# Spreading chunk two's norm and route over expert steps, and moving chunk one's key products into the last steps

### What does this kernel compute?

```python
x = x + recurrence(layernorm(x))      # gates, scan over time, group norm, output product
x = x + ffn(layernorm(x))
x = x + attention(layernorm(x))
x = x + ffn(layernorm(x))

def ffn(xt):
    scores = softmax(xt @ gate_w.T); top_vals, idx = top_k(scores, 2)
    xs = xt[:, None, :] * weights[:, :, None]
    for e in range(8):
        h  = silu(xs @ w1[e].T + b1[e])
        x2 = h @ w2[e].T + b2[e]
        x3 = xs @ w3[e].T + b3[e]
        y  = y + sum(x2 * x3 * (idx == e))
    z = silu(xt @ sw1.T) * (xt @ sw2.T) @ sw3.T
    return y + z
# attention: Q and K are turned by position: K*cos + K_swapped*sin
```

### What was edited?

Ahead of the steps, chunk one's route on VectorE no longer stops for chunk two's group norm: it is issued with only one product of the shared expert between its pieces, and `a_normed(1)` comes behind it. On TensorE the gate transposes of chunk one come ahead of the shared expert's down product, chunk two's output product `a_out(1)` goes behind the first gate rows, 6 identity products are added ahead of `turn(2)`, and others are cut (9 to 4, 4 to 0). Chunk two's norm is spread over the slots -1, 0 and 1, its transposes move from slot 0 to 2, its logits from 1 to 3, its route over the slots 3 to 6, and its gate transposes from 5 to 6; the first gate row of chunk two is then issued behind slot 6's extra work. The 11 identity products ahead of `turn(3)` are gone and the 11 ahead of the gate transposes become 7. At the end of the steps chunk one's last norm starts one slot earlier (from slot 10), its transposes move from slot 14 to 13, and both key products go into slots 14 and 15, where VectorE evicts each with bias and angle in one operation; before, ScalarE added the bias and GpSimd multiplied the angle. The 33 identity products during chunk two's norm stay.

```diff
@@ -658,6 +658,8 @@
             w = CW[j]
             pe.wait_ge(S["h"], n + 1)
             pe.wait_ge(S["zx"], 1 if n <= E else 2 if n < 2 * E else 3)
+            if n == 1:
+                pe.wait_ge(S["ax"], NC)
             if n >= 2:
                 pe.wait_ge(S["prod"], n - 1)
             nc.tensor.matmul(X2B[n % 2][:, 0:w], WEXP[:, 2, e, :], HB[:, n % 2, 0:w], start=True, stop=True).then_inc(S["x2"], 1)
@@ -725,17 +727,19 @@
         def f_tensor_steps(pe, first, count, beside):
             end = first + count
             gate_rows(pe, first)
-            keep_warm(pe, BANK[7], WARM["inputs_2" if first else "inputs_0"])
+            keep_warm(pe, BANK[7] if first else BANK[6], WARM["inputs_2" if first else "inputs_0"])
             gate_rows(pe, first + 1)
             beside(first - 1)
             for n in range(first, end):
                 up_first(pe, n)
-                if n + 2 < end:
+                if n + 2 < end and n + 2 != E:
                     gate_rows(pe, n + 2)
                 up_third(pe, n)
                 if n > first:
                     down(pe, n - 1)
                 beside(n)
+                if n + 2 == E:
+                    gate_rows(pe, E)
             down(pe, end - 1)
 
         def f_scalar_steps(act, first, count, beside):
@@ -754,11 +758,13 @@
             gated(dve, first + 1)
             beside(first - 1)
             for n in range(first, end):
-                if n + 2 < end:
+                if n + 2 < end and n + 2 != E:
                     gated(dve, n + 2)
                 if n > first:
                     product(dve, n - 1)
                 beside(n)
+                if n + 2 == E:
+                    gated(dve, E)
             summed_last(dve, end - 2)
             product(dve, end - 1)
             summed_last(dve, end - 1)
@@ -781,7 +787,7 @@
                 pe.wait_ge(S["own"], PARTS - 1)
                 x, bank, at = XOF[:, :], Q_BANK[i], 3
             if w == 0 and i:
-                pe.wait_ge(S["kb"], 1)
+                pe.wait_ge(S["t"], 1)
             nc.tensor.matmul(bank, WB[:, at + i, :], x, start=True, stop=True).then_inc(S["use"], 1)
 
         def mark(q):
@@ -824,20 +830,13 @@
 
             bank = (K_BANK[w], KS_BANK[w])[i] if w < NC else Q_BANK[i]
             dve.wait_ge(S["use"], ANGLES * w + (i + 1 if w < NC else 2))
+            if w == 0 and i == 0:
+                dve.wait_ge(S["z"], NC)
             dve.wait_ge(S["ld_t"], 4 * 16)
             nc.vector.scalar_tensor_tensor(out=ROPE[w][i][:, 0:B_W[w]], in0=bank, scalar=col(BIAS[w][i]),
                                            in1=(SIN if i else COS)[:, w * C:w * C + B_W[w]], op0=ALU.add, op1=ALU.mult
                                            ).then_inc(S["t"], 1)
 
-
-        def b_bias(act, i):
-            act.wait_ge(S["use"], i + 1)
-            nc.scalar.activation(ROPE[0][i], (K_BANK[0], KS_BANK[0])[i], ACT.Identity, bias=col(BIAS[0][i])).then_inc(S["kb"], 1)
-
-        def b_angle_beside(pool, i):
-            pool.wait_ge(S["kb"], i + 1)
-            pool.wait_ge(S["ld_t"], 4 * 16)
-            nc.gpsimd.tensor_tensor(ROPE[0][i], ROPE[0][i], (SIN if i else COS)[:, 0:C], ALU.mult).then_inc(S["t0"], 1)
 
         def b_value_rows(dve, p):
             dve.wait_ge(S["vuse"], p + 1)
@@ -848,7 +847,7 @@
 
         def b_rotate(engine, ops, w):
             n = B_W[w]
-            engine.wait_ge(S["t" if w else "t0"], ANGLES * max(w, 1))
+            engine.wait_ge(S["t"], ANGLES * (w + 1))
             ops.tensor_tensor(ROPE[w][2][:, 0:n], ROPE[w][0][:, 0:n], ROPE[w][1][:, 0:n], ALU.add).then_inc(S[f"rot{w}"], 1)
 
         def b_first(act, w):
@@ -1101,7 +1100,7 @@
 
         block = ctx.enter_context(nc.Block())
 
-        WARM = {"x": 0, "mix": 0, "norm_2": 8, "route_0": 9, "gates_0": 4, "inputs_0": 4, "parts_3": 5, "norm_5": 33, "parts_5": 8,
+        WARM = {"x": 0, "mix": 0, "norm_2": 8, "route_0": 4, "gates_0": 0, "inputs_0": 4, "parts_3": 5, "norm_5": 33, "parts_5": 8,
                 "rows_first": 56, "sums": 2, "heads": 3, "turned": 3, "norm_6": 17, "parts_6": 4, "route_2": 12, "gates_2": 3, "inputs_2": 3, "hidden_2": 2}
 
         def nothing(n):
@@ -1165,8 +1164,6 @@
             nc.gpsimd.memset(VSUMS[:, :, :, DH:DH + 1], 1.0).then_inc(S["vsz"], 1)
             for n in range(NC * E):
                 summed(pool, n)
-            b_angle_beside(pool, 0)
-            b_angle_beside(pool, 1)
             for w in (0, 2):
                 b_rotate(pool, nc.gpsimd, w)
                 b_rest(pool, nc.gpsimd, w)
@@ -1215,22 +1212,20 @@
             f_gates(act, 0)
 
             def scalar_beside(n):
-                if n == 0:
+                if n == 2:
                     whole(act, 3, TURN_BANK[3])
-                if n == 2:
+                if n == 3:
                     f_exp(act, 1)
-                if n == 5:
+                if n == 6:
                     f_gates(act, 1)
                 if n == E - 1:
                     f_shared_gate(act, 1, 0)
                     f_shared_gate(act, 1, 1)
-                if n == E + 6:
+                if n == E + 5:
                     whole(act, 4, TURN_BANK[4])
 
             f_scalar_steps(act, 0, NC * E, scalar_beside)
-            b_bias(act, 0)
             pick_features(act)
-            b_bias(act, 1)
             nc.scalar.preload_act_table(ACT.Exp)
             b_first(act, 0)
             whole(act, 5, TURN_BANK[5])
@@ -1290,36 +1285,36 @@
             keep_warm(pe, GAB[1], 9)
             a_apart(pe, 1)
             pe.wait_ge(S["gates"], 5 * NC)
+            keep_warm(pe, TURN_BANK[2], 6)
             turn(pe, 2, TURN_BANK[2])
             a_variances(pe, 1)
-            a_bias(pe, 1)
             pe.wait_ge(S["ld_f"], 2 * 16)
             f_logits(pe, 0)
             pe.wait_ge(S["u"], NC)
             pe.wait_ge(S["ax"], 1)
             f_shared_up(pe, 0, 0)
+            a_bias(pe, 1)
+            f_shared_up(pe, 0, 1)
             a_spread(pe, 1)
-            f_shared_up(pe, 0, 1)
-            a_out(pe, 1)
+            keep_warm(pe, BANK[2], WARM["route_0"])
+            f_gate_turn(pe, 0)
             f_shared_down(pe, 0)
-            keep_warm(pe, BANK[6], WARM["route_0"])
-            f_gate_turn(pe, 0)
             keep_warm(pe, BANK[6], WARM["gates_0"])
             pe.wait_ge(S["sel"], 1)
             pe.wait_ge(S["b3l"], 1)
             pe.wait_ge(S["ld_e"], 16)
-            pe.wait_ge(S["ax"], NC)
 
             def keys_beside(n):
-                if n == 0:
+                if n == -1:
+                    a_out(pe, 1)
+                if n == 2:
                     pe.wait_ge(S["t1"], NC)
-                    keep_warm(pe, TURN_BANK[3], 11)
                     turn(pe, 3, TURN_BANK[3])
-                if n == 1:
+                if n == 3:
                     f_logits(pe, 1)
-                if n == 5:
+                if n == 6:
                     pe.wait_ge(S["ctr"], NC)
-                    keep_warm(pe, GTURNB[1], 11)
+                    keep_warm(pe, GTURNB[1], 7)
                     f_gate_turn(pe, 1)
                 if n == E - 1:
                     f_shared_up(pe, 1, 0)
@@ -1327,17 +1322,18 @@
                 if n == E + 1:
                     f_shared_down(pe, 1)
                     f_turn_sum(pe, 0)
-                if n == E + 6:
+                if n == E + 5:
                     pe.wait_ge(S["fx"], 1)
                     turn(pe, 4, TURN_BANK[4])
+                if n == E + 6:
+                    b_use(pe, 0, 0)
                 if n == E + 7:
-                    b_use(pe, 0, 0)
+                    b_use(pe, 0, 1)
 
             pe.wait_ge(S["ld_b"], 16)
             f_tensor_steps(pe, 0, NC * E, keys_beside)
             b_values(pe, 0)
             f_turn_sum(pe, 1)
-            b_use(pe, 0, 1)
             keep_warm(pe, BANK[6], WARM["norm_5"])
             pe.wait_ge(S["fx"], NC)
             turn(pe, 5, TURN_BANK[5])
@@ -1348,7 +1344,7 @@
                     b_use(pe, w, i)
             b_values(pe, 1)
             keep_warm(pe, BANK[0], WARM["rows_first"])
-            pe.wait_ge(S["t"], 4)
+            pe.wait_ge(S["t"], 6)
             pe.wait_ge(S["vg"], NC)
             for u in range(AHEAD):
                 if u == UNITS + 1:
@@ -1444,27 +1440,32 @@
             expert_rows(dve)
             run(a_group_scale(dve, 1))
             route = f_route(dve, 0)
-            some(route, 3)
+            some(route, 5)
+            f_shared_mult(dve, 0, 0)
+            run(route)
+            f_shared_mult(dve, 0, 1)
             a_normed(dve, 1)
-            f_shared_mult(dve, 0, 0)
-            some(route, 3)
-            f_shared_mult(dve, 0, 1)
-            a_add(dve, 1)
-            run(route)
-            f_shared_add(dve, 0)
-            dve.wait_ge(S["ax"], 2)
             norm_1 = norm(dve, LANES[1], 3)
             route = f_route(dve, 1)
             pieces = norm(dve, LANES[0], 4)
 
             def keys_beside(n):
```

(25 more changed lines are left out.)

### Where does the old version spend its time?

The page is one execution under the profiler, slowest core; times in us unless marked ns, Lnnn a source line. Parts: engine busy times, 40 slices in busy tenths (PEclk is TensorE's granted clock), DMA queues, the critical chain, the costliest instruction groups (busy, mean ns, idle before and its releaser), DMA issues.

```text
span 265.8 us, 3971 instructions; the slowest of 8 cores (261.1 to 265.8 us)
## 1 busy us (share of the span) xinstructions
PE 237.1 (89%) x1440; PEld 145.9 (55%) x1440; DVE 158.8 (60%) x388; ACT 103.1 (39%) x197; POOL 35.5 (13%) x35
## 2 busy tenths in 40 slices
PE   0299997979998999999999997959999989999993
PEld 0187764666643533533389696635544433589662
DVE  5887597294539644379488712919877720065433
ACT  1626132101333233234432230026787878602441
POOL 8000000000012331033252340000000000000041
PEclk9999997599999999999999999979999999999999
DMA  5269100026200000000000675844000000000000
GB/s 133 69 185 280 71 0 0 0 72 149 59 1 0 0 2 0 0 0 0 2 1 0 150 185 133 187 154 87 0 4 0 3 0 2 0 2 1 0 1 21
DMA packets 10986, 13.00 MB, mean 49 GB/s; under 512 B 969, under 2 KB 8954, under 8 KB 10746
## 3 DMA queue, kind: packets, MB, share of 16 engines
q1 hardware_dynamic: 9895, 12.28, 18.3%
q10 hardware_dynamic: 1072, 0.47, 0.7%
HBM read 7.86 MB, written 3.08 MB: 41 GB/s over the span
## 4 chain that ended last, share of the span: by engine, by line
PE 59%; DVE 18%; DMA 9%; SPq 4%; ACT 4%; issue 4%; POOL 0%; ACTq 0%; DVEq 0%
PE BKP L639 6%; PE BK L989 6%; PE BKP L314 4%; PE BK L1019 4%; PE BKP L941 4%; DMA q_parts<-PRTQ 3%; PE BK L663 3%; PE BKP L629 3%; DMA QH<-NGM 3%; SPq L892 2%; DMA WA<-in_w_a 2%; PE BKP L663 2%; DVE PRD L683 2%; PE BK L629 2%; PE BK L610 2%
## 5 line engine op out<-in xcount | busy, mean ns | idle before, releaser
L950 DVE TENSOR_REDUCE MR<-BKP 128x1 f32<-128x1024 f32 x32 | 38.0, 1220 | 22.3 <-PE BKP L941 22.3
L697 POOL TENSOR_TENSOR Y<-Y,PRD 128x512 f32<-128x512 f32 (+1 forms) x17 | 18.9, 1112 | 207.1 <-DVE PRD L683 207.1
L620 DVE TENSOR_TENSOR XM<-BK,XF 128x512 f32<-128x512 f32 (+1 forms) x24 | 14.4, 601 | 30.3 <-PE BKP L639 24.5
L989 PE MATMUL BK<-QH,SCR 128*128 128x256 bf16 x128 | 24.8, 284 | 4.7 <-DMA QH<-NGM 3.1
L314 PE MATMUL BKP<-CONST 128*128 128x128 f32 x232 | 28.8, 277 | 0.0
L314 PEld LDWEIGHTS BKP<-CONST 128*128 128x128 f32 x232 | 27.3, 192 | 1.5 <-issue 1.1
L639 PE MATMUL BKP<-XM,WEXP 128*128 128x512 f32 (+1 forms) x48 | 23.6, 573 | 0.0
L314 PEld LDWEIGHTS BK<-CONST 128*128 128x128 f32 x190 | 22.6, 192 | 1.8 <-issue 1.0
L997 ACT ACTIVATE X3S<-BK 128x512 f32<-128x512 f32 x32 | 18.6, 596 | 11.8 <-PE BK L989 11.4
L314 PE MATMUL BK<-CONST 128*128 128x128 f32 x190 | 22.7, 275 | 0.0
L989 PEld LDWEIGHTS BK<-QH,SCR 128*128 128x128 bf16 x128 | 9.8, 99 | 21.9 <-ACT X3S L997 6.2
(11 more groups left out here) (212 smaller groups left out, 386.5 us busy)
## 6 DMA issues: line engine op xcount, KB each, us to landing
SCR<-QH SPq DMA_DIRECT2D x1, 1760.0 KB
k_parts<-PRT SPq DMA_DIRECT2D x4, 288.0 KB, 4.2
k_parts<-PRT SPq DMA_DIRECT2D x2, 576.0 KB, 8.5
SCR<-k_parts SPq DMA_DIRECT2D x4, 288.0 KB
SCR<-k_parts SPq DMA_DIRECT2D x2, 576.0 KB
X<-in_x SPq DMA_DIRECT2D x2, 256.0 KB, 5.3
COS<-in_cos SPq DMA_DIRECT2D x1, 512.0 KB, 6.5
SIN<-in_sin SPq DMA_DIRECT2D x1, 512.0 KB, 6.2
```

What stands on the lines that cost most here:

```text
L620: nc.vector.tensor_tensor(XM[:, n % 2, 0:CW[j]], GATEB[:, 0:CW[j]], cols(XF, j), ALU.mult).then_inc(S["xm"], 1)
L697: nc.gpsimd.tensor_tensor(Y[:, j % 2, 0:w], Y[:, j % 2, 0:w], PRD[:, e % 2, 0:w], ALU.add).then_inc(S["y"], 1)
L950: nc.vector.tensor_reduce(MR[:, r % 2, u % UNITS:u % UNITS + 1], MXB[u % 2][:, :, :], AX.XY, ALU.max).then_inc(S["mr"], 1)
L989: last = nc.tensor.matmul(SCB[s % 2][:, i * OW:(i + 1) * OW], keys(h, kt * P, P), QH[:, h * OW:(h + 1) * OW], start=True, stop=True)
```

### How fast was the old version?

| what | value |
|---|---|
| time, median of 3 runs | 267.14 us (266.18 to 269.16) |
| profiled execution, its own time | 267.97 us |
| span of its slowest core | 265.8 us (cores: 261.1 to 265.8) |
| PE busy | 237.1 us (89%) |
| DVE busy | 158.8 us (60%) |
| ACT busy | 103.1 us (39%) |
| POOL busy | 35.5 us (13%) |
| chain that ended last | PE 59%, DVE 18%, DMA 9% |

### What was predicted before the run?

Two stretches were taken as bound by VectorE-TensorE hand-overs, not either engine's work. 7 to 10.5 us by step 7, a little under 1 and about 0.7 at the end sum to 8.5 to 12, likeliest 10.1: 257.0 us, range 253.5 to 261.5.

### What happened to the run time?

Change in run time: -3.5%.

| | before | after |
|---|---|---|
| time, median | 267.41 us (266.18 to 269.16, 4 runs) | 257.88 us (257.36 to 259.23, 4 runs) |
| ratio | | 0.9647, 95% interval 0.958 to 0.9714 |
| span of the slowest core in the profile | 265.8 us (core 5) | 255.6 us (core 6) |

A forecast was written before the change was run, and what follows sets the result against it.

The forecast's parts named there:

- The entry: Ahead of the steps: chunk one's gate transposes start at 52 to 55 instead of 60.88, step 0 at 57 to 60.
- The steps: Step 0 to step 7: 23.5 us plus 3 to 4; step 7 starts at 84 to 88, not 94.72.
- The end: End of the expert steps: a little under 1 us from chunk one's transposes, about 0.7 us from the angles.
- moving chunk one's transposes: At the end of the steps: should spare a little under 1 us of waiting.
- the 0.7 us for the angles: Chunk two's last norm: angles off GpSimd spare up to 3 us, but 33 identity products stay, leaving about 0.7 us.
- The identity products as a bound: Chunk two's last norm: 33 identity products, 7.53 us, end near 143 on the old scale, against transposes at 143.76.
- the likeliest case: Whole kernel: a gain of 10.1 us within 8.5 to 12, giving 257.0 us.
- The way to slower: Inside the steps: half clock returns for half of them, some 13 us more, ending at 270 us; chance of slower 0.02.

### Why was the prediction right on the time, and wrong about the end of the steps?

The main cause of the 9.5 us lies ahead of and inside the first seven expert steps. From chunk two's scan to step 0 it took 6.1 us less (27.9 to 21.8): some 3.4 because TensorE's granted clock no longer fell to half, some 2.7 by the new order of TensorE's and VectorE's work. From step 0 to step 7 it took 3.6 us less (30.86 to 27.29), by shorter hand-overs between VectorE and TensorE. Everything behind step 7 gave nothing: from step 7 to the transposes of chunk two's last norm it took 49.2 us before (94.56 to 143.76 in the timeline) and 49.2 after (84.41 to 133.58).

**The entry: right.** The prediction put the gate transposes at 52 to 55 and step 0 at 57 to 60; they came at 51.8, just ahead of that range, and 57.1. It made the lower values depend on the granted clock, and that was the right condition. Before, TensorE was busy 1.96 of the 4 us from 38 to 42, with a wait of 1.57 us for chunk one's norm, then the clock was 0.60 and 0.50 for the logits and shared products; after, with six identity products in that gap, it was busy 3.56 of the same 4 us and the clock stayed at 1.00. The windows of core 5 before and of core 6 after, then the wait before in core 5's timeline:

```profile
38.00:42.00 4.00, 1.96 (x10) 0.97 (x9) 3.69 (x16) 1.63 (x3) 0.00 (x0) 1.00 0.00 0
42.00:46.00 4.00, 4.00 (x17) 2.46 (x15) 3.06 (x10) 0.60 (x1) 0.00 (x0) 0.60 0.00 0
...
38.00:42.00 4.00, 3.56 (x26) 2.89 (x24) 3.58 (x21) 2.32 (x3) 0.00 (x0) 1.00 0.00 0
```

```profile
41.69 0.63 PE L288 MATMUL BK<-CONST,XN 128*128 128x128 f32 x4 [1.57 <-DVE XN L262]
```

The Trainium skill, TensorE: Matmul & The Clock Gate, section "What's actually happening", says that the array's clock is held down by default and that activity releases it; these two cores agree, 0.50 behind a half idle stretch and 1.00 behind a busy one. But a busy stretch did not hold the clock in every core, as the part on the hardware below shows.

What the six added identity products and the new order are worth was separated by runs. With the six alone on the old kernel the clock stayed up in one core of eight; there the entry, from the scan to step 0, took 24.5 us, so the clock is worth 3.4 us and the order another 2.7. In the other cores it fell all the same and the time gained only 1.7 us. With the new order but without the six the clock fell in every core, the entry took 22.5 to 27.2 us and the kernel 264.0 us (before it, on that chip, 269.1). Both are needed: the slowest core sets the time, so a clock that holds in most cores isn't enough. Even both together held it in 28 of 40 cores over five profiles; where it fell, the entry took 0.65 us more in eleven cores and 3.95 in one.

**The steps: right in the sum, with two errors that offset each other.** The prediction counted seven whole steps at 3.36 us and 3 to 4 us for transposes, logits, gate transposes and the deferred gate row, and put step 7 at 84 to 88; it came at 84.47. From step 0 to step 7 that is 26.5 to 27.5, and 27.3 was measured. But the first of the seven has no down product and took 2.45 us, and a plain step took 3.31 in the timeline, so the plain steps were 22.3 us, 1.2 less than counted, and the extra work was 5.0, 1 to 2 more. So the closeness is in part luck. With this part alone put back, step 0 to step 7 took 31.2 us in every core and the kernel 263.1 us (before it, on that chip, 269.1).

The waits that the change took away, core 5 before:

```profile
66.26 2.62 PE L314 MATMUL BK<-CONST 128*128 128x128 f32 x22
69.09 0.66 PE L288 MATMUL BK<-CONST,XN 128*128 128x128 f32 x4 [0.21 <-DVE XN L262]
...
87.84 2.62 PE L314 MATMUL BK<-CONST 128*128 128x128 f32 x22
90.97 0.40 PE L546 MATMUL BK<-IDENTB,R 128*128 128x128 bf16 x4 [0.51 <-DVE R L539]
```

At chunk two's norm 3.0 us were won: step 0 to 1 fell from 5.88 to 2.45, and its transposes now cost 0.43 between steps 2 and 3. At the route 0.6 were won: step 5 to 6 took 7.50 before, step 6 to 7 takes 6.92 now. So the chunk switch still costs 3.6 us above a plain step: TensorE bridges 2.4 us with seven identity products and a wait of 0.70 until the route's last piece, and then waits 0.68 us for the gates.

**The end: wrong in both halves.** The prediction gave a little under 1 us for moving chunk one's transposes one slot forward, and about 0.7 us for taking the angles from GpSimd. The sum of the two was 0.1 us. The first step that failed is "moving chunk one's transposes should spare a little under 1 us of waiting". The wait moved with them: VectorE's norm started one slot earlier, but its last pieces ran into GpSimd's expert sum. The timeline of core 5 before and, behind the first dots, of core 6 after:

```profile
125.60 1.02 PE L663 MATMUL BKP<-HB,WEXP 128*128 128x512 f32 x2
127.23 0.63 PE L288 MATMUL BK<-CONST,XN 128*128 128x128 f32 x4 [0.61 <-DVE XN L262]
...
111.86 2.06 DVE L262 TENSOR_SCALAR XN<-X,BMV,RS 128x128 f32<-128x128 f32 x4
112.02 1.30 POOL L699 TENSOR_TENSOR Y<-Y,PRD 128x512 f32<-128x512 f32 x1 [2.35 <-DVE PRD L685]
...
114.07 0.63 PE L288 MATMUL BK<-CONST,XN 128*128 128x128 f32 x4 [0.20 <-DVE XN L262]
```

The norm's last four operations (L262), which take 1.11 us elsewhere, took 2.06. A product behind L663 can start 0.86 us after it, so before, the transposes started 0.77 us late (125.60 to 127.23). After, they started 0.37 us late, and two gate rows shortly ahead of them, which waited for VectorE too, 0.08 and 0.30: 0.75 together. So nothing was spared.

The second step that failed is the 0.7 us for the angles, read from the stretch behind chunk two's sum alone. That stretch became 1.26 us shorter, but 0.86 of it is the second key product, which moved from behind the sum to ahead of it, on the same engine. And VectorE, which now evicts the key products with their angles, makes its last additions later, so that the sum's transposes start 1.28 us behind the products ahead of them where it was 1.00. Together 1.1 us were lost up to the sum and 1.3 won behind it. With the whole end part put back, step 0 to the transposes of chunk two's last norm took 76.6 us against 76.46.

**The identity products as a bound: right.** The prediction said that GpSimd's interference would cost chunk two's last norm up to 3 us less and that the 33 identity products would hide most of it. From the start of the addition ahead of it to its end the norm took 5.35 us after (126.41 to 131.76) and 8.33 before (135.28 to 143.61), 3.0 us less, and the transposes followed the products, not the norm. With 24 products instead of 33 they came 1.67 us earlier in every core, and the kernel took 257.0 us beside 259.4 for 33 on the same chip.

The terms sum to 9.7 us in the traces (6.1 and 3.57 won, 0.1 lost in step 7, 1.12 lost and 1.26 won at the end) against 10.1 predicted: the entry and the steps gave some 1.3 us more than the 8.4 that the likeliest case left them (10.1 less 1.7), the end and step 7 some 1.7 less. So that the time came within 0.9 us of the forecast is in part luck.

The way to slower that the prediction named, the half clock back inside the steps, came only in small: in none of the first profile's cores, and over all five profiles with this order of the steps in 8 of 40, behind step 7, at 1.65 us each. Its price of 13 us fits half of the first eight steps at twice 3.36; for half of all sixteen it would be 27.

### What carries over to other kernels?

When an engine waits in a pipeline, spread the slow chain of the other engine over earlier steps and let each result arrive a step ahead of its use; read the gain as start to start between two fixed points, in every core. Moving a product along the engine that is the bound gains nothing until it comes off the path to the next wait. Filler work that keeps the clock up is a floor under the stretch it fills: when the real work there gets shorter, count the filler again. It also makes a fall of the clock rarer and not impossible, so look at all cores and more than one profile.

### What did the runs show of the hardware?

The clock falls in some cores and not in others with the same instructions. In a second profile of the kernel after, cores 1 and 7 were busy alike from 38 to 46 us (3.53 of the first 4 us in both), and one fell. Windows of core 1, then of core 7:

```profile
42.00:46.00 4.00, 3.85 (x31) 3.37 (x30) 3.40 (x11) 1.44 (x3) 0.00 (x0) 1.00 0.00 0
46.00:50.00 4.00, 4.00 (x6) 0.98 (x4) 3.69 (x12) 1.13 (x3) 0.00 (x0) 0.52 0.00 0
...
42.00:46.00 4.00, 3.86 (x32) 3.38 (x31) 3.40 (x11) 1.48 (x3) 0.00 (x0) 1.00 0.00 0
46.00:50.00 4.00, 4.00 (x10) 1.52 (x9) 3.69 (x12) 1.55 (x4) 0.00 (x0) 1.00 0.00 0
```

What decides between the two cores no run here shows. In the same profile the clock fell just behind the hand-over between step 6 and step 7 in two of eight cores. Core 4, windows and then TensorE's timeline:

```profile
82.00:86.00 4.00, 2.61 (x15) 1.11 (x13) 1.92 (x2) 0.74 (x2) 1.18 (x1) 1.00 0.00 0
86.00:90.00 4.00, 4.00 (x7) 1.64 (x6) 0.74 (x2) 1.13 (x2) 0.00 (x0) 0.58 0.00 0
```

```profile
83.29 0.40 PE L546 MATMUL BK<-IDENTB,R 128*128 128x128 bf16 x4 [0.71 <-DVE R L539]
84.37 0.39 PE L610 MATMUL BK<-GT,SEL 48*128 48x512 bf16 x1 [0.68 <-ACT GT L554]
...
86.51 2.07 PE L639 MATMUL BKP<-XM,WEXP 128*128 128x512 f32 x2
```

Behind gaps of 0.71 and 0.68 us the third product took 2.07 us instead of 1.13, and step 7 took 8.49 us instead of 6.84: where the clock fell, it cost 1.65 us. Core 0, busy 2.62 of the same first 4 us, stayed at 1.00. Over the five profiles with the new schedule in the steps 8 of 40 cores fell here; over the three with the old one, where 11 identity products stand ahead of the gate transposes, none of 24 did, and step 7 took 6.74 in each.

A small VectorE operation on SBUF that meets one of GpSimd's can be held to its end. Timeline of core 6 after:

```profile
108.42 1.26 POOL L699 TENSOR_TENSOR Y<-Y,PRD 128x512 f32<-128x512 f32 x1 [2.72 <-DVE PRD L685]
108.44 1.25 DVE L210 TENSOR_TENSOR NA<-NA,NV 128x4 f32<-128x4 f32 x1
109.73 0.16 DVE L213 SCALAR_TENSOR_TENSOR NY<-NA,NY 128x4 f32<-128x4 f32 x1
```

Four elements per partition took 1.25 us, to the end of GpSimd's operation (109.69 and 109.68), where its neighbour took 0.16. Not every operation is held: the eviction of the first key product, which reads PSUM, took 0.75 us beside GpSimd's addition (118.69 and 118.66), as the second did ahead of one (122.64). The Trainium skill, SBUF — State Buffer, section "Who interferes with whom", says that a VectorE instruction with two SBUF inputs contends with a GpSimd instruction that reads SBUF, and that whichever comes second waits out the whole of the first; the trace agrees.
